# Expert outputs: gathered by token and summed at the end, or weighted and scattered with addition as each expert is done

## The edit

As each expert is done, ScalarE multiplies its output by the tokens' weights while it copies it out of PSUM (the weight now travels in the same table as the token's number), and GpSimd scatters the rows with addition into a DRAM tensor `acc`, one addition behind the other. The shared result of groups 0 to 2 is stored into `acc` itself; for groups 3 to 7 `acc` is filled with zeros at the start of the kernel. The sums at the end load `acc` (and `sh` beside it for groups 3 to 6) per group of 512 tokens, one group every 17 ticks from tick 629. The experts come every 4.5 ticks from tick 322, routing every 36 ticks from tick 16, with the input's load issued earlier. The last group is normalised tile by tile, added on VectorE to the loaded residual, and stored plainly.

```diff
+            sp.wait_ge(zero_ready, 1)
+            for g in range(EARLY_SUMS, T * NB // BANK):
+                sp.dma_start(acc_dram.rearrange("(g t p) c -> g p t c", p=P, t=GT)[g], att[:, 0:GT, :]).then_inc(zeroed, DMA)
...
-                if not first:
+                if first:
+                    dve.wait_ge(zeroed, (T * NB // BANK - EARLY_SUMS) * DMA)
+                else:
                     dve.wait_ge(norm_out, b * NX * DMA)
...
+EARLY_SUMS = 3
 EARLY = 3
-R_UNITS = 6
-E_UNIT = 48
...
-    R0, R_EVERY = 3 * TICKS, R_UNITS * TICKS
+    R0, R_EVERY = 2 * TICKS, 36
     r_at = [None] + [R0 + R_EVERY * (g - 1) for g in range(1, NG)]
-    RESIDUAL, STATS, ROOT, NORM, TRANS, PARTS_AT, LOGITS, PICKS_AT, EXPS, PLACES = 0, 4, 7, 8, 16, 24, 26, 27, 32, 36
-    E0 = E_UNIT * TICKS
-    E_EVERY = 3
-    e_at = [E0 + E_EVERY * e for e in range(NE)]
-    C0 = e_at[-1] + 6
-    C_EVERY = 5
-    c_at = [C0 + C_EVERY * n for n in range(NT)]
+    RESIDUAL, STATS, ROOT, NORM, TRANS, PARTS_AT, LOGITS, PICKS_AT, EXPS, PLACES = 0, 5, 8, 9, 16, 24, 26, 27, 32, 36
+    E0 = r_at[LAST] + PLACES + 54
+    e_at = [E0 + 9 * e // 2 for e in range(NE)]
+    C0 = e_at[-1] + 24
+    C_EVERY = 17
+    c_at = [C0 + C_EVERY * g for g in range(LAST)]
     END = NG * SPAN
...
-        SLOTS, XG = 4, 3
+        SLOTS, XG, YS = 4, GT, 4
...
-            xg = [eb(f"xg{s}", [P, C], F32) for s in range(XG)]
-            y = [eb(f"y{s}", [P, C], F32) for s in range(2)]
+            y = [eb(f"y{s}", [P, C], F32) for s in range(YS)]
             xT = [eb(f"xT{s}", [P, C], F32) for s in range(2)]
+            xg = [h2[:, s, :] for s in range(XG)]
...
+            def store_last(t):
+                sp.wait_ge(out_sum, t + 1)
+                sp.dma_start(out_v[LAST][:, t, :], beside_of(LAST)[:, t, :]).then_inc(last_out, DMA)
+
             def load_acc(g):
-                if g >= 2:
-                    sp.wait_ge(acc_out[g % 2], g // 2 * DMA)
-                for s in range(2):
-                    sp.wait_ge(stored[s], 2 * (g + 1) * DMA)
-                sp.dma_start(acc[g % 2][:], sh_dram.rearrange("(g t p) c -> g p t c", p=P, t=GT)[g]
-                             ).then_inc(acc_in[g % 2], DMA)
+                if g >= AS:
+                    sp.wait_ge(acc_out[g % AS], g // AS * DMA)
+                sp.dma_start(acc[g % AS][:], acc_dram.rearrange("(g t p) c -> g p t c", p=P, t=GT)[g]
+                             ).then_inc(acc_in[g % AS], DMA)
+                if g >= EARLY_SUMS:
+                    if g >= EARLY_SUMS + 2:
+                        sp.wait_ge(summed, g - EARLY_SUMS - 1)
+                    if g < LAST:
+                        for s in range(2):
+                            sp.wait_ge(stored[s], 2 * (g + 1) * DMA)
+                        src = sh_dram.rearrange("(g t p) c -> g p t c", p=P, t=GT)[g]
+                    else:
+                        src = out_v[g]
+                    sp.dma_start(beside_of(g), src).then_inc(beside_in[(g - EARLY_SUMS) % 2], DMA)
...
+                    if r < LAST:
+                        load_x(r + 1)
                 for r in group_at(k, PARTS_AT):
...
-                    sp.dma_start(sh_v[g, t], out[:, t % 2, :]).then_inc(stored[t % 2], DMA)
+                    sp.dma_start((acc_v if g < EARLY_SUMS else sh_v)[g, t], out[:, t % 2, :]).then_inc(stored[t % 2], DMA)
...
-                    store_y(e)
-                if k == e_at[-1] + 6:
+                if k == C0 - 10:
 
                     sp.wait_ge(y_psum, NE)
-                    for s in range(2):
-                        sp.wait_ge(y_out[s], NE // 2 * DMA)
+                    sp.wait_ge(added, NE * DMA)
                     load_acc(0)
                     load_acc(1)
-                for n in tile_at(k, 12):
-                    c = n // GT
-                    if n % GT == GT - 1 and c + 2 < LAST:
-                        load_acc(c + 2)
-            for s in range(2):
-                sp.wait_ge(acc_out[s], (LAST + 1) // 2 * DMA + s * DMA)
+                    load_acc(2)
+                for c in range(AS, NG):
+                    if k == max(C0 + C_EVERY * (c - 1) + 3, SPAN * (c + 1) if c < LAST else 0):
+                        load_acc(c)
+                if g == LAST and u > HC and j == TICKS - 1:
+                    store_last(u - HC - 1)
+            store_last(GT - 1)
+            sp.wait_ge(last_out, GT * DMA)
...
+            def add(e):
+
+                if e:
+                    pool.wait_ge(added, e * DMA)
+                else:
+                    for s in range(2):
+                        pool.wait_ge(stored[s], EARLY_SUMS * 2 * DMA)
+                pool.wait_ge(y_done, e + 1)
+                pool.indirect_dma_start(acc_dram, bass.IndirectOffsetOnAxis(ap=tok_tab[:, e, 0:1], axis=0), y[e % YS][:], None,
+                                        bounds_check=N - 1, oob_is_err=False, compute_op=ALU.add).then_inc(added, DMA)
+
+            def accumulate(g):
+                pool.wait_ge(normed, GT * (g + 1))
+                pool.dma_start(out_v[g], acc[g % AS][:], accum_op=ALU.add).then_inc(acc_out[g % AS], DMA)
+
+            for k in range(E0 - 2 * TICKS, END):
                 g, u, j = unit_of(k)
-                if (u, j) == (HC, 0):
+                if (u, j) == (HC, 0) and g < LAST:
                     load_hT(g + 1)
                 for e in expert_at(k, 0):
                     if e + XG < NE:
                         gather(e + XG)
-
-            def accumulate(n, tiles, held):
-
-                g, t = divmod(tiles[0], GT)
-                pool.wait_ge(normed, n)
-                pool.dma_start(out_v[g][:, t:t + len(tiles), :], acc[g % 2][:, t:t + len(tiles), :], accum_op=ALU.add
-                               ).then_inc(held, DMA)
-
-            pool.wait_ge(x1_out, LAST * DMA)
-            pool.wait_ge(y_psum, NE)
-            for s in range(2):
-                pool.wait_ge(y_out[s], NE // 2 * DMA)
-            refill = min(n for n in range(NT) if c_at[n] >= SPAN * (LAST - 1) + HC * TICKS) + YG
-            for n in range(NT):
-                if n == refill:
-                    load_hT(LAST)
-                if n >= YG:
-                    pool.wait_ge(summed, n - YG + 1)
-                for k in range(TOP):
-                    i = (n % GT) * TOP + k
-                    pool.indirect_dma_start(yg[n % YG][:, k, :], None, y_dram,
-                                            bass.IndirectOffsetOnAxis(ap=cell[:, n // GT, i:i + 1], axis=0),
-                                            bounds_check=CELLS - 1, oob_is_err=False).then_inc(yg_in[n % YG], DMA)
-                if n % GT == GT - 1 and n // GT >= 1:
-                    g = n // GT - 1
-                    accumulate(BATCHES[g][-1] + 1, BATCHES[g], acc_out[g % 2])
-            for tiles in TAIL:
-                accumulate(tiles[-1] + 1, tiles, acc_out[LAST % 2])
+                for e in expert_at(k, 7):
+                    add(e)
+                for c in sums_at(k, 10):
+                    if c == 0:
+                        pool.wait_ge(x1_out, LAST * DMA)
+                    accumulate(c)
...
-                if e >= 2:
-                    act.wait_ge(y_out[e % 2], e // 2 * DMA)
-                act.copy(y[e % 2][:], ps[:, BANK_Y, :]).then_inc(y_done, 1)
...
-                dve.tensor_tensor(share[:, g], top_exp[:], kept[:].rearrange("p (t k) -> p t k", k=TOP), ALU.mult)
+                dve.tensor_tensor(pair[:, g, :, 1::2].bitcast(F32), top_exp[:], kept[:].rearrange("p (t k) -> p t k", k=TOP), ALU.mult)
...
-            def combine(n):
-
-                g, t = divmod(n, GT)
-                dst = acc[g % 2][:, t, :]
-                steps = Steps(dve, dve_sum, n, TOP - 1)
-                if t == 0 and g < LAST:
-                    dve.wait_ge(acc_in[g % 2], (g // 2 + 1) * DMA)
-                if t == 0 and g == LAST:
-                    dve.wait_ge(acc_out[g % 2], g // 2 * DMA)
-                dve.wait_ge(yg_in[n % YG], (n // YG + 1) * TOP * DMA)
-                for k in range(TOP):
-                    rows, part = yg[n % YG][:, k, :], share[:, g, t, k:k + 1]
-                    if g == LAST and k == 0:
-                        last = dve.tensor_scalar(dst, rows, part, None, ALU.mult)
-                    else:
-                        last = dve.scalar_tensor_tensor(dst, rows, part, dst, ALU.mult, ALU.add)
-                    if k == TOP - 1:
-                        last.then_inc(summed, 1)
-                        dve.wait_ge(summed, n + 1)
-                    else:
-                        steps.link(last)
+            def combine(g):
+
+                dve.wait_ge(acc_in[g % AS], (g // AS + 1) * DMA)
+                if g >= EARLY_SUMS:
+                    dst = acc[g % AS][:]
+                    dve.wait_ge(beside_in[(g - EARLY_SUMS) % 2], ((g - EARLY_SUMS) // 2 + 1) * DMA)
+                    dve.tensor_tensor(dst, dst, beside_of(g), ALU.add).then_inc(summed, 1)
```

(133 more changed lines are left out.)

10 lines of the change are left out of this document (3 added, 7 removed).

## What the kernel has to compute

```python
def _layernorm(x, axis=-1, eps=1e-05): ...          # no weights, no bias

def _L0_ffn_ref(x, Wr, router_bias, Wg, Wu, Wd, Sg, Su, Sd):
    E, K, H = (64, 4, 128)
    S, HS = (2, H * K)
    CAP = 128
    flat = x.reshape(N, Dx)
    scores = jax.nn.softmax(flat @ Wr + router_bias, axis=-1)
    topk_scores, topk_idx = jax.lax.top_k(scores, K)
    topk_scores = topk_scores / topk_scores.sum(-1, keepdims=True)
    eid, w = topk_idx.reshape(-1), topk_scores.reshape(-1)
    tok = jnp.repeat(jnp.arange(N), K)
    oh = jax.nn.one_hot(eid, E, dtype=jnp.int32)
    pos = (jnp.cumsum(oh, axis=0) * oh).sum(-1) - 1
    valid = pos < CAP
    xb = jnp.zeros((E, CAP, Dx), x.dtype).at[eid, pos].set(flat[tok], mode='drop')
    h = jax.nn.silu(jnp.einsum('ecd,edh->ech', xb, Wg)) * jnp.einsum('ecd,edh->ech', xb, Wu)
    yb = jnp.einsum('ech,ehd->ecd', h, Wd)
    y = yb[eid, jnp.minimum(pos, CAP - 1)] * (w * valid)[:, None]
    out = jnp.zeros((N, Dx), x.dtype).at[tok].add(y)
    hs = jax.nn.silu(jnp.einsum('nd,sdh->nsh', flat, Sg)) * jnp.einsum('nd,sdh->nsh', flat, Su)
    return out + jnp.einsum('nsh,shd->nd', hs, Sd)

x = x + _layernorm(attention(_layernorm(x)))        # x: (4, 1024, 512) f32, 16 heads, causal
x = x + _layernorm(_L0_ffn_ref(_layernorm(x)))
```

## The kernel as it stood

| what | value |
|---|---|
| time, median of 3 | 1863.1 us |
| the profiled execution, its own time | 1868.92 us |
| its span in the trace | 1867.2 us |
| TensorE matmul busy, of the span | 88% |
| VectorE, ScalarE, GpSimd busy | 54%, 44%, 32% |
| TensorE at full clock, starts of the three matmuls of a tick and of the next one | 1811.65, 1811.87, 1812.10, 1812.33 us |
| starts of two successive experts' hidden matmuls in the chain of waits | 1392.25 and 1397.46 us |
| one indirect DMA, GpSimd's time (the gather of expert outputs, the scatter into the table) | 1106 and 1109 ns |
| last expert's matmul in the chain of waits | 1625.62 us |
| last statistics on VectorE, last accumulation issued | 1842.27 and 1847.42 us |
| after it in the chain, time with nothing that the profile shows | 9.63 us |

### One profiled run, no edit

One profiled execution on the slowest core, in us unless ns is written; L12 is line 12 of the kernel. 1 busy time (PEld: TensorE's weight loads), 2 busy tenths in 40 slices (PEclk: granted clock), 3 DMA queues, 4 the chain that ended last, 5 costly groups with the idle time before them and its releaser, 6 DMA issues. The chain is left out here.

```text
span 1867.2 us, 26771 instructions
## 1 busy us (share of the span) xinstructions
PE 1644.9 (88%) x8992; PEld 1114.7 (60%) x8992; DVE 999.9 (54%) x2170; ACT 827.5 (44%) x1012; POOL 599.5 (32%) x877
## 2 busy tenths in 40 slices
PE   5989999799997999979968999997999999956675
PEld 4753357433674336733346887876888888844454
DVE  5865349653595536945457566661222222177584
ACT  2557745677356774577623333331222222123232
POOL 0004410145002440035414554344112112177772
PEclk8989999999998999989979999998999999988888
DMA  3010000200002000021045465635879888666753
GB/s 113 1 46 1 0 1 12 80 1 0 2 12 80 1 0 1 23 91 68 23 141 209 174 220 186 248 136 163 250 250 301 254 248 290 202 178 178 212 104 47
DMA packets 101710, 212.25 MB, mean 114 GB/s; under 512 B 17537, under 2 KB 17665, under 8 KB 99808
## 3 DMA queue, kind: packets, MB, share of 16 engines
q1 hardware_dynamic: 76864, 156.49, 23.4%
q0 software_dynamic: 24736, 54.30, 11.9%
HBM read 157.52 MB, written 72.55 MB: 123 GB/s over the span
## 5 line engine op out<-in xcount | busy, mean ns | idle before, releaser
L328 POOL TENSOR_TENSOR probs<-probs,tri 128x128 f32<-128x128 f32 x512 | 229.0, 472 | 697.5 <-ACT probs L505 695.6
L505 ACT ACTIVATE probs<-ps_att,tau_sb 128x1024 f32<-128x1024 f32 (+1 forms) x320 | 338.5, 1116 | 119.0 <-PE ps_att L415 118.5
L440 PE MATMUL ps_att<-probs,v_now 128*33 128x512 f32 (+3 forms) x1536 | 285.5, 501 | 0.5
L745 DVE COPY sums<-ps_att 33x512 f32<-33x512 f32 x128 | 87.9, 687 | 236.2 <-PE ps_att L440 234.2
L69 PE MATMUL ps_ffn<-hT_now,weights 128*128 128x512 f32 x384 | 175.8, 458 | 36.9 <-DVE prod_sh L1489 33.9
L415 PE MATMUL ps_att<-qT,kT 128*128 (+4 forms) x768 | 165.8, 337 | 31.3 <-ACT probs L505 26.2
L1120 POOL DMA_INDIRECT tok<-pair,cell x128 | 142.0, 1109 | 118.0 <-DVE cell L1546 81.5
L69 PE MATMUL ps_att<-weights,hT_hi 128*128 128x512 f32 x384 | 164.5, 428 | 8.2 <-issue 6.0
L440 PEld LDWEIGHTS ps_att<-probs,v_now 128*33 128x33 f32 x1536 | 77.7, 112 | 156.7 <-issue 127.9
L1181 POOL DMA_INDIRECT yg<-y_all,cell x128 | 141.5, 1106 | 71.2 <-issue 41.2
L415 PEld LDWEIGHTS ps_att<-qT,kT 128*128 (+1 forms) x768 | 62.4, 99 | 163.6 <-issue 105.0
(11 more groups left out here) (182 smaller groups left out, 2928.3 us busy)
## 6 DMA issues: line engine op xcount, KB each, us to landing
w_gu<-in_L_ffn_Wg SPq DMA_DIRECT2D x64, 256.0 KB, 3.8
w_gu<-in_L_ffn_Wu SPq DMA_DIRECT2D x64, 256.0 KB, 4.3
w_d<-in_L_ffn_Wd SPq DMA_DIRECT2D x64, 256.0 KB, 5.0
y_all<-y SPq DMA_DIRECT2D x64, 256.0 KB, 5.1
hT<-hT_route SPq DMA_DIRECT2D x7, 2048.0 KB, 7.5
hT_now<-hT POOLq DMA_DIRECT2D x7, 2048.0 KB, 8.5
xb<-in_L_attn_x SPq DMA_DIRECT2D x4, 2048.0 KB, 8.6
norm<-att SPq DMA_DIRECT2D x16, 512.0 KB, 2.8
```

The costliest lines, as they stand in the source:

```text
L328: last = pool.tensor_tensor(block_at, block_at, tri[:], ALU.mult)
L440: last = pe.matmul(ps[s * ODD:s * ODD + VW, BANK_SUM + f, col:col + n * P], v_now[:, slot, s, kb, :], probs[:, (2 * g + s) % GROUPS, at:at ...
L505: act.activation(probs[:, i % GROUPS, 0:width], ps[:, (i % 2) * GB:(i % 2 + 1) * GB, :].rearrange("p a b -> p (a b)")[:, 0:width], ACT.Exp ...
L745: dve.tensor_copy(sums[rows, f * BANK:(f + 1) * BANK], ps[rows, BANK_SUM + f, :]).then_inc(sums_done, 1)
```

## On the chip

Run time went down by 1.5%.

The changed kernel took 1837.5 us, the median of 4 runs (1833.7 to 1839.1), beside 1863.3 us for the kernel before; the ratio is 0.985, with a 95% interval of 0.983 to 0.987. It is 26 us faster, where 74 us were forecast.

The account below looks back on a forecast made before the run. The prediction took TensorE to be the engine to fill in the second half, idling behind the experts for VectorE's products, queued behind sums awaiting gathered rows. Sum: 1863 - 67 - 11 - 9 + 13 = 1789 us, range 1762 to 1843.

Parts of the forecast that it names:

- the end: Behind the last expert: removing gathers and weighted sums lets TensorE's work finish sooner, 67 us gained.
- the last tile: At the kernel's end: a plain store of one tile instead of an accumulation of two saves 9 us.
- the whole 87 us: Last expert to TensorE's end: 216 us against 129 us of ticks; 87 us winnable, 20 left for added loads and store.
- The additions: Scatters into `acc`, strictly one after another: 6.3 us each against a beat of 6.2 us; 13 us put on stalls.
- the start: Before the first expert: 54 ticks instead of 36 after the routing take back some 11 of 13.1 us of wait.
- the routing's faster pace: Ahead of the experts: routing every 36 ticks squeezes 3 MB of transfers into some 10 us, costing a few us.

## Afterwards

### Why the prediction was wrong by 48 us

In what follows a tick is three matmuls of the shared experts, 0.68 us at full clock; the whole schedule is laid out in 768 of them.

**The main cause of the 26 us gained is the end.** Behind the last expert the kernel before ran 111.8 us above what its 191 remaining ticks take at full clock, the changed one 33.4 us above its 159: 78.4 us gained. With the gathers and weighted sums left out of the kernel before, it took 1808.1 us instead of 1865.6, so they held some 57 us. The rest must lie in the new arrangement of the loads and stores of the end, whose parts were not tried one by one; in the kernel without gathers a chain of accumulating stores (9.1 us) and loads (5.6 us) into two buffers still stood there.

The prediction gave 67 us for this and 9 us for the last tile, 76 together, so the size of this step came out. Its working did not, and a part of the agreement is luck. It took TensorE's work before to end at about 1842 us; that was the work of the last group's second tile, and two more tiles followed, as the kernel before shows:

```profile
1851.99 0.39 PE L71 MATMUL ps_ffn<-d_hi,aT_lo 128*128 128x512 f32 x1
...
1858.29 1.18 POOL L1166 DMA_DIRECT2D out<-acc  x1 [9.66 <-ACT acc L1399]
```

So not 87 but 97 us stood above the ticks there until TensorE's last matmul at 1852.4 us, and in the changed kernel 26 us, not 20: 71 us gained. Behind TensorE's last matmul the span ran 14.8 us on, now 7.6 us: 7 us gained. The prediction also laid the whole 87 us on the gathers and sums, of which they held less than 60.

**The additions were sized nearly right, but sought in the wrong place.** 13 us were forecast, as stalls of TensorE, from 6.3 us for one. One landed after the 5.1 us that were forecast, but took GpSimd 1.6 us to issue, not 1.0, and they came every 6.5 us. With plain scatters in their place and the first experts' weights asked for later in both, the kernel went from 1809.6 to 1800.6 us: 9 us, and 11.2 us by the spans of the two profiled executions. Of these only 0.7 us lay among the experts; the rest is lateness behind the last one. In the changed kernel the last addition was issued 14 us after the last down matmul. The 78.4 us above are what is left after this cost.

**The step that failed is the start.** The prediction took the first expert to be held by the table of its rows alone, let 54 ticks between the last routing and the first expert take back 11 of the 13.1 us of wait, priced the routing's faster pace at "a few us" of transfers, and left even these out of its sum. Instead the way to the first expert cost 42.4 us more than its ticks, for two reasons.

The first is the order of SyncE's queue, which the prediction did not have. SyncE asks for the first experts' weights at tick 270 and stands there until GpSimd's last scatter and memsets are done. In the kernel before that tick was 350, and the stores of the shared result which it held up, of ticks 359 and after, came shortly before the experts. ScalarE waited 28.0 us there too, as the kernel before shows (1150 to 1300 us):

```profile
ACT out_sh L1380 <- DMA sh<-out_sh: 28.0, 1, 28.0
```

But TensorE lost only the 13.1 us at the first expert's rows. In the changed kernel the stores of ticks 271 to 287 stood behind it, with more than 30 ticks of shared work still to come before the experts; ScalarE waited 34.3 us, TensorE 24.6 us, and the granted clock was 0.73 from 1250 to 1300 us. With these weights asked for at tick 288, and nothing else changed, the kernel took 1809.6 us instead of 1837.5 (0.967 of the kernel before, instead of 0.985), and the first expert came 23.4 us sooner in the block. The Trainium skill, page "DMA: Bandwidth & Descriptors", section on the anatomy of one DMA, states that a DMA's semaphore wait is made by the issuing sequencer before dispatch. The trace agrees: a store whose tile was ready at 1227.8 us was issued at 1258.4 us, behind SyncE's wait.

The second is the routing's pace: with the first reason taken away the first expert came 316.4 us after the block's first transpose, 1.1 of them wait for its rows, where the kernel before, without its wait and with 62 ticks fewer, would have needed 284.3 us. 31.0 us were still lost, not "a few us". The prediction looked at the transfers, 3 MB in 10 us. In the changed kernel with the later weights they are a small part: with the next rows loaded ahead of the 2 MB store, VectorE's wait for them fell from 8.8 to 0.4 us and the kernel gained 3.3 us, within the noise. The pace as such costs: put alone into the kernel before, with the first group at tick 16 instead of 24, it made that 29 us slower. With 40 ticks for a group instead of 36 the loss ahead of the experts fell from 31.0 to 15.5 us. Not all of the 31.0 us need be the pace. 4.4 us are one wait of TensorE for VectorE's share in the first group's routing (`hT_route`); it stands alike in every kernel that routes the first group at tick 16, the one with 40 ticks among them, and not in the kernel before. What else the 15.5 us are that were still lost at 40 ticks stays open. What in the pace costs is argued, not shown: VectorE was busy for 134.6 of the 200 us from 1000 on (before 126.2), and its routing pieces stand in one queue with the products that TensorE waits for. 40 ticks are also five whole units of 8 and 36 are not; length and alignment were not told apart.

The sum, by the spans of the two profiled executions, which differ by 30.9 us where 74 were forecast: the start was to come 11 us sooner beside its ticks and came 42.4 us later, 53 us missed; 4.5 us lost among the experts instead of 13 and 78.4 us of better end instead of 76 stand against it with 11 us. Of the 53 us the order of the queue makes 23.4 and the rest ahead of the experts, the pace above all, 31.0; the 1 us too many is wait at the first expert, of which 1.1 us were left where 2.1 were forecast. The medians of the runs differ by 26 us, 5 less than the two spans.

### What to carry to other kernels

When work is moved forward in a schedule, look at every queue that it passes: a request that waits for another engine holds all that stands behind it, and what was hidden just ahead of one stage can lie bare in the middle of another. Where stages share an in-order engine, try a faster pace by itself, and do not price it by the bytes alone: with 12 ticks less for each group 31 us were lost here, and 4 of them given back returned half. Compare a serial chain's time from one link to the next with the beat of what feeds it: here 6.5 us an addition stood against 6.3 us an expert, and the lateness appeared behind the last one, not at the engine that feeds them.

### What the runs showed of the hardware

- A scatter of 128 rows of 2 KB with addition took GpSimd 1.58 us, without it 1.01 us, and landed after 5.2 and 3.9 us (medians of 64, in two kernels that differ in this alone), while the 16 DMA engines were busy for 0.76 to 0.92 of a window of 50 us in the first and 0.55 to 0.77 in the second (1300 to 1650 us).
- TensorE's clock after its wait of 24.6 us, with a granted clock of 0.73 in the 50 us around it: the shared matmuls started 0.43 us apart until 1276 us (the level of 1.2 GHz), and 0.23 us apart after it (2.4 GHz). In the chain of waits of the changed kernel:

```profile
1274.23 0.43 PE ps_ffn L70
1274.66 0.43 PE ps_ffn L71
...
1291.11 0.23 PE ps_ffn L71
```

- The kernel before, with its gathers and weighted sums left out, ran 57 us faster and still accumulated 1 MB into `out` in 9.1 us (median of 7), as with the gathers. The gathers on the same queue had not stretched that transfer.
